# Multiplying v ahead of q and k in an attention layer, with three homes for v and six slots a turn

**Trace summary.** The page is one execution under the profiler, slowest core; times in us unless marked ns, Lnnn a source line. Parts: engine busy times, 40 slices in busy tenths (PEclk is TensorE's granted clock), DMA queues, the critical chain, the costliest instruction groups (busy, mean ns, idle before and its releaser), DMA issues.

```text
span 592.8 us, 15244 instructions
## 1 busy us (share of the span) xinstructions
PE 584.1 (99%) x4843; PEld 534.9 (90%) x4843; DVE 460.6 (78%) x1607; ACT 416.6 (70%) x1261; POOL 470.3 (79%) x419
## 2 busy tenths in 40 slices
PE   9999999999999999999999999999999999999995
PEld 8989988899888999888999888999888998889974
DVE  5668887788877787877788877788777878777887
ACT  6887866668766678766678666687666787666780
POOL 0889877887778888778987778977788887789773
PEclk9999999999999999999999999999999999999998
DMA  8246456666566565555565566665655655555662
GB/s 263 68 133 166 116 152 158 170 170 151 146 160 158 158 180 139 151 157 157 157 177 143 148 157 158 168 152 144 162 157 157 177 142 147 147 163 140 164 184 80
DMA packets 69975, 91.56 MB, mean 154 GB/s; under 512 B 10304, under 2 KB 65856, under 8 KB 69952
## 3 DMA queue, kind: packets, MB, share of 16 engines
q1 hardware_dynamic: 69952, 91.27, 58.5%
HBM read 29.89 MB, written 12.58 MB: 72 GB/s over the span
## 4 chain that ended last, share of the span: by engine, by line
PE 97%; DVE 2%; DMA 1%; issue 0%; POOL 0%; POOLq 0%; SPq 0%
PE bank_s L270 68%; PE bank_c L337 14%; PE bank_s L321 13%; PE bank_c L270 1%; DMA xT_raw<-xT_dram 1%; PE bank_s L416 0%; PE bank_c L423 0%; PE bank_s L423 0%; DVE stats L658 0%; DVE y L653 0%; DVE probs L622 0%; POOL rstd L810 0%; DVE xT_lo L675 0%; DVE ctx_lo L634 0%; POOLq L37 0%
## 5 line engine op out<-in xcount | busy, mean ns | idle before, releaser
L804 POOL TENSOR_TENSOR probs<-probs,inv 128x512 f32<-128x512 f32 x192 | 196.0, 1042 | 88.0 <-DVE inv L629 87.9
L477 ACT ACTIVATE probs<-probs,least 128x256 f32<-128x256 f32 x384 | 190.5, 499 | 6.7 <-DVE least L622 6.5
L622 DVE CUSTOM_DVE_ANT_0 probs<-bank_s,mask 128x256 f32<-128x256 f32 x384 | 140.8, 417 | 46.6 <-PE bank_s L321 46.6
L642 DVE STREAM_TRANSPOSE blocks<-probs 128x512 f32<-128x512 f32 x186 | 129.7, 702 | 28.3 <-POOL probs L804 28.3
L516 ACT COPY v<-bank_s 128x384 f32<-128x384 f32 x62 | 26.8, 483 | 147.1 <-PE bank_c L337 146.3
L816 POOL TENSOR_TENSOR qk_lo<-qk,qk_hi 128x512 fp32r<-128x512 f32 x93 | 124.6, 1353 | 0.3 <-ACT qk_hi L500 0.2
L337 PE MATMUL bank_c<-probsT,v 128*64 128x256 f32 x720 | 84.3, 383 | 0.0
L270 PE MATMUL bank_s<-xT_hi,wq_hi 128*128 128x256 f32 x288 | 83.5, 291 | 0.0
L270 PE MATMUL bank_s<-xT_hi,wk_hi 128*128 128x256 f32 x288 | 80.7, 280 | 0.0
L270 PE MATMUL bank_s<-xT_lo,wq_hi 128*128 128x256 f32 x288 | 80.1, 279 | 0.3 <-DVE xT_lo L675 0.3
L270 PE MATMUL bank_s<-xT_hi,wk_lo 128*128 128x256 f32 x288 | 80.4, 279 | 0.0
(11 more groups left out here) (76 smaller groups left out, 1455.9 us busy)
## 6 DMA issues: line engine op xcount, KB each, us to landing
probsT<-blocks SPq DMA_DIRECT2D x480, 96.0 KB, 2.1
xT_raw<-xT_dram SPq DMA_DIRECT2D x32, 384.0 KB, 3.2
resid<-x_dram SPq DMA_DIRECT2D x32, 384.0 KB, 4.7
out_dram<-y SPq DMA_DIRECT2D x31, 384.0 KB, 5.1
adj_in<-adj_dram SPq DMA_DIRECT2D x32, 64.0 KB, 2.8
blocks<-blocks SPq DMA_DIRECT2D x16, 96.0 KB, 2.2
wq_raw<-wq_dram SPq DMA_DIRECT2D x3, 192.0 KB, 4.2
wk_raw<-wk_dram SPq DMA_DIRECT2D x3, 192.0 KB, 4.1
```

The lines of the kernel that those rows point to most:

```text
L477: e = act.activation(probs[:, h, j, :], probs[:, h, j, :], ACT.Exp, bias=least[:, h, j:j + 1], scale=-1.0, accum_out=total[:, h, j:j + 1])
L622: m = dve.tensor_tensor_reduce(probs[:, h, j, :], bank_s[h][:, j * T:(j + 1) * T], mask[par][:, j, :], -SCALE, LEAST_START, ALU.add, ALU.m ...
L642: t = dve.transpose(blocks[par][:, :, :, h].rearrange("p k r j b -> p j (k r) b"), probs[:, h].rearrange("p j (m a) -> p j m a", a=BLOCK))
L804: pool.tensor_tensor(probs[:, h], probs[:, h], inv[:, h, :].unsqueeze(2).to_broadcast((P, J, T)), ALU.mult).then_inc(probs_done[h], 1)
```

**Timings so far.**

- median time of 3 runs: 595.33 us
- lowest, highest: 594.79, 595.48 us
- the profiled execution's own time: 594.85 us
- its span in the profile: 592.8 us
- granted TensorE clock: 0.997 of full speed
- TensorE busy: 584.1 us (99%)
- VectorE busy: 460.6 us (78%)
- ScalarE busy: 416.6 us (70%)
- GpSimd busy: 470.3 us (79%)

**Task.**

```python
q = _heads(seq_inputs @ Wq + bq)
k = _heads(seq_inputs @ Wk + bk)
v = _heads(seq_inputs @ Wv + bv)
scores = jnp.einsum('bhqd,bhkd->bhqk', q, k) / np.sqrt(HEAD_SIZE)
bias = jnp.where(graph_mask, 0.0, NEG)[:, None]
probs = jax.nn.softmax(scores + bias, axis=-1)
ctx = jnp.einsum('bhqk,bhkd->bhqd', probs, v)
ctx = ctx.transpose(0, 2, 1, 3).reshape(seq_inputs.shape[0], seq_inputs.shape[1], H)
...
x = _layernorm(x + ctx @ Wf + bf)
```

**Patch.** In all slots but the first TensorE projects v right behind the scores, then q and k. v goes to banks 0 and 1, q and k to banks 2, 3 and 4, and each waits for the masking of its new bank. The scores of the first part (banks 0 and 1) now wait for both copies of v, and the waits of the other parts change with their banks. There are three homes of v in SBUF, so that ScalarE copies v out in the slot that projects it, between exponentials, and copies q and k out behind the last exponential. GpSimd makes all six divisions, then the low part of x, then the low parts of q and k. The loop has six slots in its body, since the par of a slot has a period of two and the home of v one of three. The diff, without the lines that only hand `third` through:

```diff
--- before.py
+++ after.py
@@ -27,6 +27,11 @@
+TURN = 6
...
+V_BANK = (0, 1)
+QK_BANK = (2, 3, 4)
@@ -70,7 +75,7 @@
         qk_hi, qk_lo = sb("qk_hi", [P, C, 2, T], F32R), sb("qk_lo", [P, C, 2, T], F32R)
-        v = pair("v", [P, J, H])
+        v = [sb(f"v{i}", [P, J, H]) for i in range(3)]
         probs = sb("probs", [P, HEADS, J, T])
@@ -146,6 +151,9 @@
+        def v_place(n, j):
+            return bank_c[:, j * 512:j * 512 + H] if isinstance(n, int) and n == 0 else bank_s[V_BANK[j]][:, 0:H]
@@ -158,13 +166,15 @@
             for s in range(LOOP[0]):
-                slot(s, s % 2, s + 1)
-            with engine.Fori(LOOP[0] + 1, LOOP[1], 2) as odd:
-                slot(odd - 1, 0, odd)
-                slot(odd, 1, odd + 1)
+                slot(s, s % 2, s + 1, (s + 1) % 3)
+            with engine.Fori(LOOP[0] + 1, LOOP[1] - TURN + 2, TURN) as second:
+                for i in range(TURN):
+                    s = second + (i - 1) if i > 1 else second if i else second - 1
+                    slot(s, i % 2, second + i if i else second, (LOOP[0] + i + 1) % 3)
             for s in range(LOOP[1], B - 1):
-                slot(s, s % 2, s + 1)
+                slot(s, s % 2, s + 1, (s + 1) % 3)
@@ -274,25 +284,27 @@
                 half = "qk".index(kind) * T
-                return product3(bank_s[c][:, half:half + T],
+                return product3(bank_s[QK_BANK[c]][:, half:half + T],
                                 lambda i: (w_hi[kind][:, i, cols], xT_hi[par][:, i, :]),
...
-                wait(pe, masked[c], n)
-                if c == 0:
-                    wait(pe, x_lo_done, n + 1)
+                wait(pe, masked[QK_BANK[c]], n)
+                if c == 0 and isinstance(n, int) and n == 1:
+                    pe.wait_ge(x_lo_done, n + 1)
                 project("q", c, par)
...
-                wait(pe, masked[3 + j], n)
+                wait(pe, masked[V_BANK[j]], n)
+                if j == 0:
+                    wait(pe, x_lo_done, n + 1)
                 rows = slice(j * P, (j + 1) * P)
-                to = bank_c[:, j * 512:j * 512 + H] if isinstance(n, int) and n == 0 else bank_s[3 + j][:, 0:H]
+                to = v_place(n, j)
                 product3(to,
@@ -302,16 +314,12 @@
                 if c == 0:
+                    if not isinstance(s, int) or s > 0:
+                        wait(pe, v_done[1], s + 1)
+                    wait(pe, y_done[1], s - 2)
+                if c == 1:
                     wait(pe, qk_out_done[1], s + 1)
-                    wait(pe, y_done[1], s - 2)
-                v_here = not isinstance(s, int) or s > 0
-                if c == 1:
-                    wait(pe, qk_out_done[2], s + 1)
-                    if v_here:
-                        wait(pe, v_done[0], s + 1)
                 if c == 2:
-                    if v_here:
-                        wait(pe, v_done[1], s + 1)
                     wait(pe, y_done[0], s - 2)
@@ -323,7 +331,7 @@
-            def context(n, c, par):
+            def context(n, c, par, third):
                 if c == 0:
@@ -335,7 +343,7 @@
                         last = pe.matmul(bank_c[e * D:(e + 1) * D, c * T:(c + 1) * T],
-                                         v[par][:, kc, h * D:(h + 1) * D],
+                                         v[third][:, kc, h * D:(h + 1) * D],
                                          probsT[:, kc, :, h].rearrange("p i j b -> p j i b"),
@@ -350,7 +358,7 @@
-                    wait(pe, qk_out_done[0], n + 4)
+                    wait(pe, v_done[0], n + 4)
                 product3(y_bank(n, j)[:, 0:H],
@@ -375,16 +383,22 @@
                 if has(s + 1):
-                    for c in range(C):
-                        project_qk(s + 1, c, 1 - par)
-                    for j in range(J):
-                        project_v(s + 1, j, 1 - par)
+                    if isinstance(s, int) and s == 0:
+                        for c in range(C):
+                            project_qk(s + 1, c, 1 - par)
+                        for j in range(J):
+                            project_v(s + 1, j, 1 - par)
+                    else:
+                        for j in range(J):
+                            project_v(s + 1, j, 1 - par)
+                        for c in range(C):
+                            project_qk(s + 1, c, 1 - par)
                 if has(s - 2):
@@ -392,7 +406,7 @@
                     for c in range(C):
-                        context(s - 1, c, 1 - par)
+                        context(s - 1, c, 1 - par, (third + 1) % 3)
@@ -442,7 +456,7 @@
                     late_context(c, bank_c[:, c * T:(c + 1) * T],
-                                 lambda kc, h: moved_late[:, kc, :, h].rearrange("p i j b -> p j i b"), v[1 - n % 2])
+                                 lambda kc, h: moved_late[:, kc, :, h].rearrange("p i j b -> p j i b"), v[(n - 1) % 3])
                 for h in range(3, HEADS):
@@ -451,7 +465,7 @@
                     late_context(c, late_bank(c),
-                                 lambda kc, h: turned[:, h, kc].rearrange("p j t -> p (j t)"), v[n % 2])
+                                 lambda kc, h: turned[:, h, kc].rearrange("p j t -> p (j t)"), v[n % 3])
                 for j in range(J):
@@ -482,14 +496,17 @@
                 act.wait_ge(xT_in[par], dmas(n, par))
-                wait(act, v_mm[J - 1], n - 1)
+                if isinstance(n, int) and n <= 3:
+                    wait(act, v_mm[J - 1], n - 1)
+                else:
+                    wait(act, qk_mm[C - 1], n - 1)
                 act.copy(xT_hi[par][:], xT_raw[par][:]).then_inc(x_hi_done, 1)
...
                 wait(act, qk_done[c], n)
-                act.activation(qk[:, c, 0, :], bank_s[c][:, 0:T], ACT.Identity, bias=bcol[:, 0, c:c + 1])
-                act.activation(qk[:, c, 1, :], bank_s[c][:, T:2 * T], ACT.Identity, bias=bcol[:, 1, c:c + 1]
+                act.activation(qk[:, c, 0, :], bank_s[QK_BANK[c]][:, 0:T], ACT.Identity, bias=bcol[:, 0, c:c + 1])
+                act.activation(qk[:, c, 1, :], bank_s[QK_BANK[c]][:, T:2 * T], ACT.Identity, bias=bcol[:, 1, c:c + 1]
                                ).then_inc(qk_out_done[c], 1)
@@ -508,12 +525,11 @@
-            def copy_v(n, j, par):
+            def copy_v(n, j, third):
...
                 wait(act, v_mm[j], n + 1)
-                wait(act, c_mm[1], n - 1)
-                there = bank_c[:, j * 512:j * 512 + H] if isinstance(n, int) and n == 0 else bank_s[3 + j][:, 0:H]
-                act.copy(v[par][:, j, :], there).then_inc(v_done[j], 1)
+                wait(act, c_mm[1], n - 2)
+                act.copy(v[third][:, j, :], v_place(n, j)).then_inc(v_done[j], 1)
@@ -550,22 +566,22 @@
                     ctx_high(s - 2, 0)
+                if has(s):
+                    exps(s, 3)
                 if more:
-                    qk_out(s + 1, 0)
-                    qk_high(s + 1, 0)
-                if has(s):
-                    exps(s, 3)
+                    copy_v(s + 1, 0, third)
                 if has(s - 2):
...
                     exps(s, 4)
+                if more:
+                    copy_v(s + 1, 1, third)
+                if has(s):
                     exps(s, 5)
                 if more:
-                    for c in range(1, C):
+                    for c in range(C):
                         qk_out(s + 1, c)
                         qk_high(s + 1, c)
-                    for j in range(J):
-                        copy_v(s + 1, j, 1 - par)
@@ -816,27 +832,22 @@
                 if has(s):
-                    for h in range(3):
+                    for h in range(HEADS):
                         divide(s, h)
...
                 first = isinstance(s, int) and s == 0
-                if has(s + 1) and not first:
-                    qk_low(s + 1, 0)
-                if has(s):
-                    for h in range(3, HEADS):
-                        divide(s, h)
+                if has(s + 2) and not first:
+                    x_low(s + 2, par)
                 if has(s + 1):
-                    if first:
-                        qk_low(s + 1, 0)
-                    qk_low(s + 1, 1)
-                    qk_low(s + 1, 2)
-                if has(s + 2):
+                    for c in range(C):
+                        qk_low(s + 1, c)
+                if first:
                     x_low(s + 2, par)
```

More of the change, by code:

```diff
@@ L216, in move_blocks, with slot @@
                                      ).then_inc(moved[par], 16)
-            def slot(s, par, after):
+            def slot(s, par, after, third):
                 if has(s + 3):
@@ L552, in slot @@
                     ctx_high(s - 2, 0)
-                if more:
-                    qk_out(s + 1, 0)
-                    qk_high(s + 1, 0)
                 if has(s):
                     exps(s, 3)
+                if more:
+                    copy_v(s + 1, 0, third)
                 if has(s - 2):
```

**Effect.** The edit cost 1.1% of the run time.

The changed kernel took 602.12 us (median of 6 runs, 599.28 to 603.39) against 595.0 us (594.79 to 595.48) for the kernel before on the same chip. The ratio is 1.0109, 95% interval 1.009 to 1.0127: slower by 1.1%.

A forecast was written before the change was run, and what follows sets the result against it. TensorE was taken to bound the kernel, busy 584.1 of 592.8 us. Sum: 595.3 - 0.9 (copy of v) + 0.6 (second copy of v) + 0.5 (low parts) = 595.5 us; predicted 595.4 us, range 594.2 to 596.7.

The forecast's parts named there:

- The prediction of no change: Whole kernel: 595.4 us, a time within 0.2% of the kernel before, chance 0.70.
- The step that failed: TensorE: its multiplications, their shapes and number stay, so a slot can gain only what TensorE still waits for in it.
- The strongest rival: Low parts of q and k 0.1 us late in each of 28 slots: 598 us; slower had chance 0.13.
- The wait for the copy of v: Scores of the second part, every second loop slot and some six unrolled: 18 slots at 0.05 us, 0.9 us gained.
- the second copy of v: First slot: the first scores now wait for this copy, costing about 0.6 us, once.
- GpSimd's low parts: Slot after the first: x's low part comes ahead of those of q and k, which scores need; 0.5 us waiting.

**Why the prediction was wrong.**

**The cause of the loss.** The prediction of no change (595.4 us) left out the jump back of the loop. With six slots in the body TensorE fetches all instructions of the body anew in each turn, and stands idle at each of the three jumps until they begin to come: 1.86, 1.88 and 2.36 us, together 6.1 us, in a profiled span that grew by 7.3 us. At each jump it begins again 1.7 to 1.8 us after a packet of instructions has landed. Four runs show the cause. The kernel before with only the body lengthened to six slots took 601.92 us against 595.21. The changed kernel with TensorE's slots written out without a loop took 596.86 us, and TensorE no longer stood idle at the jumps. With no loop on any engine it took 593.62 us, and with four slots in the body (and a fourth home of v) 593.71 us. So the six-slot body cost 602.12 - 593.71 = 8.4 us, more than the change lost as a whole. The profiled spans differ by as much (600.1 and 591.7 us): 6.1 us of it are idle time, 1.5 us the lowered clock behind it, and 0.5 us a beginning that came later in that execution.

**The step that failed** is the first one: that TensorE's multiplications stay as they are, so that a slot can only gain what TensorE still waits for in it. That holds of the work and not of the code. The diff says that the body of the loop becomes three times as long. The page of before held a sign that this could matter: one of its instruction queues moved only 12 packets, 0.20 MB. Later runs showed that this is TensorE's queue, and that all slots written out take 38 packets, 0.62 MB; so the two slots of the body were fetched once and then held. A body that is held can be outgrown. No term of the sum and none of the rivals stood for it: the jumps were put at nothing, and measured 6.1 us of idle time. The strongest rival (q and k's low parts late by 0.1 us in each slot) didn't happen, and no run shows such a wait in the loop.

The Trainium skill, "Runtime: NRT & Kernel Launch", section "Instruction fetch mechanics", says that TensorE holds 128 KiB of instructions, refilled by DMA in blocks of 16 KiB, and that a taken branch whose target isn't in "the current 2-page window" forces a fetch before execution goes on. The trace agrees with the block: 0.72 MB in 44 packets is 16.4 KB each. It agrees with the fetch at a jump only for the body of six slots. As an estimate from the packets, a slot is 19 KB ((38 - 15) / 20 packets, from written out code) to 25 KB ((15 - 12) / 2 packets, from the longer body). Two slots are then 38 to 49 KB and four 75 to 98 KB; both are more than two blocks, and both jumped back without a new packet, so here the measurement decides. Six slots are 113 to 147 KB, on either side of 128 KiB (131 KB). At what size a body stops being held no run shows, beyond that it lies between four slots and six.

**The lowered clock.** After one of the three waits the granted clock fell to 0.50 of full speed (1.2 GHz) for a few microseconds, so that the same scores and projections took 1.5 us longer. The kernels whose TensorE doesn't stop at a jump show 1.00 until the last few microseconds of their profiles, so the fall goes with the idle time. It may not come in every execution: the fastest of the changed kernel's six runs, 599.28 us, had a mean granted clock of 0.998, the others, 600.95 to 603.39 us, 0.995 or 0.996. The runs with four slots a turn spread over 0.7 us only.

**The gain in the slots was there, and larger than forecast.** The wait for the copy of v was put at 0.05 us in 18 slots, 0.9 us. These are the projections of the fourth slot and of the last one in the chain of waits (start, us, what), of the kernel before and then of the changed kernel with four slots a turn:

```profile
63.76 12.86 PE bank_s L270 x90
...
549.36 12.86 PE bank_s L270 x90
```

```profile
64.35 12.93 PE bank_s L280 x90
...
548.29 12.83 PE bank_s L280 x90
```

That is 485.60 and 483.94 us for 27 slots, a gain of 1.66 us. About 0.9 us of it lies in the scores and what stands between them and the projections: 2.36 and 2.41 us in turn before, 2.35 us after, as forecast. The wait is where it was put: ahead of the second part of the scores the matmuls of before start 0.17 instead of 0.12 us apart in every second slot, and with four slots a turn always 0.12. The other 0.8 us was not foreseen: the projections and output products of a slot take 12.83 us instead of 12.86. What brings it is open.

**The beginning.** Forecast were 0.6 us of waiting for the second copy of v and 0.5 us for GpSimd's low parts. The wait for v came (0.7 us). The low parts came only some 0.1 us late: with four slots a turn the last of them is ready at 45.24 us, and the matmuls that take it start at 45.30, 0.22 instead of 0.12 us behind the ones ahead of them. The scores of the slot behind took 0.16 us longer, 0.15 of it a wait for the first masking. These losses are near the forecast in all. What was not foreseen is a gain: in the kernel before, the second part of the very first scores starts 0.40 us behind the last matmul of the first part, after the change 0.11, and from the start of the chain's first products to the projections of the first slot 12.50 us (6.48 to 18.98) became 12.11 (6.60 to 18.71). At the fourth slot the kernel with four slots a turn is 64.35 - 63.76 = 0.59 us behind, 0.12 of it because its work began later.

**Sum without the jumps:** 592.8 - 1.66 + 0.59 = 591.7 us of span, which is what the kernel with four slots a turn shows; 593.71 us in the measured time of the runs, where the prediction's sum was 595.5. The gain and the cost at the beginning were off in the same direction, by 0.8 and 0.5 us; the term that was not named, the jumps with 6.1 us and the clock behind them, decided.

**What to carry to other kernels.**

A change that lengthens the body of a loop can have a price of its own, outside of every dependency: count the instructions of the body on the busiest engine, and read in the instruction queues whether a turn is fetched again. Idle time that the profile puts down to nothing ("issue"), at equal distances, one turn apart, is the sign. If a ring of buffers sets the period of the loop, one more buffer may give a shorter body: here four homes with period two gave four slots a turn, where three gave six, and turned a loss of 1.1% into a gain of 0.3%.

**What the runs showed of the hardware that was not expected.**

- VectorE pays for the jump too, and more: it stood idle 2.9 to 3.8 us at each jump of the six-slot body, 0.4 us at each of the 11 jumps of the two-slot body (4.7 us in all), and not visibly with four. In the changed kernel this was hidden behind TensorE's own wait: TensorE waited there for no masking. With TensorE's loop written out it cost 1.0 us a jump.
- The idle time of TensorE at a jump is what is left of a nearly fixed time. From the start of the packet that is fetched to the next multiplication 2.65 to 3.05 us passed at all six jumps of the two kernels with six slots a turn. The packet began at the end of the last multiplication where TensorE stood 2.72 us, and 1.17 us ahead of it where it stood 1.88 us of 3.05.
- The granted clock fell after only one jump of three in each profile, and not always the one with the longest wait: in the changed kernel after 2.36 us and not after 1.86 and 1.88; in the kernel before with six slots a turn after 1.88 us (0.71 in the mean of the 3.2 us behind it, 0.50 from 411.4 to 414.2) and not after 2.72 and 2.13 (1.00). The length of the idle time alone doesn't tell it.
- 592 us of straight code (31 slots on every engine, 0.62 MB of TensorE's instructions) ran without a stop of TensorE for fetching, as fast as a loop that is held: 593.62 against 593.71 us.
